# A row shift in a gated feed-forward stage: by DMA a pair ahead, in place of products on TensorE

## The chip, the cores and the metric

One Trainium2 chip, one NeuronCore. The program is one launch; its inputs and its output lie in HBM. The metric is device time in microseconds (us), the median of several executions of the same kernel. Beside them stands one execution taken by the hardware profiler, and every row below is from that one.

The engines that matter here: PE (TensorE, matrix products into PSUM; PEld is its weight load), DVE (VectorE), ACT (ScalarE), POOL (GpSimd) and SP (SyncE, which here only issues DMAs). 16 DMA engines move the bytes.

## The reference, cut to what matters

Two blocks work on 8 batches of 512 tokens with 128 features. The second block holds a six-layer local transformer, and the change lies in its feed-forward half. Each layer shifts the upper 64 features of every token one token on, both before the attention and before the feed-forward part:

```
def shift_tokens(t):
    a, s = jnp.split(t, 2, -1)
    s = jnp.pad(s, ((0, 0), (1, 0), (0, 0)))[:, :-1]
    return jnp.concatenate([a, s], -1)

def ffn_layer(x, g, bln, W1, b1, W2, b2):
    mu = x.mean(-1, keepdims=True)
    var = ((x - mu) ** 2).mean(-1, keepdims=True)
    xn = (x - mu) / jnp.sqrt(var + 1e-05) * g + bln
    hg = xn @ W1 + b1
    a, gate = jnp.split(hg, 2, -1)
    return a * jax.nn.gelu(gate, approximate=False) @ W2 + b2

for i in range(6):
    x = attn_layer(shift_tokens(x), ...) + x
    x = ffn_layer(shift_tokens(x), ...) + x
```

## The kernel before, in words

**Layout.** The stream lies in SBUF as `XL[128, 8, 5, 128]`: token `128*t + p` of batch `b` is partition `p`, slot `t + 1`; slot 0 holds zeros. To shift by one token is to take partition `p - 1` of the same slot, and for partition 0 partition 127 of the slot before.

**Order of the work.** Each engine runs its own program, written out by hand; semaphores are the only order between engines. A layer (`whole`) first runs the attention over 32 tiles (8 batches, 4 tiles each) in a software pipeline (`tiles`, `slot`): in one slot a tile is at its front (projections), the next at its middle (transposes) and a third at its back (softmax, output). The last four slots of a layer carry no new fronts after the second; the third of them is marked `order == 5`, the last `order == 4`. I call these two the tail of the attention.

Then comes the feed-forward part in four pairs: pair `p` is batch `p` (side `s = 0`) with batch `p + 4` (side `s = 1`). `layer(p, more)` on PE transposes the normalized rows `xs` of both sides (line 1587), multiplies by W1 (gate, then linear, line 1599) and by W2 (line 1612). ACT copies the transposes out with the norm's gain (line 1723) and applies the GELU (line 1731); DVE multiplies the halves (line 1904) and adds the residual (line 1914).

While pair `p` runs, the rows of pair `p + 1` are made ready. DVE copies the lower 64 features into `xs` (`copied`, line 1766); the upper 64 come shifted. PE does that in `shift` (lines 1397 and 1398): a product with a shift matrix and one with a matrix that brings partition 127 to partition 0, both of 256 columns, into a PSUM bank. ACT copies the bank into `xs` (`uppers`, line 1715). DVE then centres, POOL squares (line 1364), and DVE takes roots (`centred`, `rooted`, line 1788 `scaled`). For pair 0 the same is done in slot `order == 5` of the attention's tail: PE shifts ahead of its transposes of the softmax, ACT copies at line 1670, between its copies of those transposes (line 1666) and its copy of the transposed keys (line 1686), on which PE's line 1551 waits.

**Queues.** SP issues every DMA here, in program order. In the attention these are the windows of the values, ten DMAs a tile (lines 1268 to 1271, `VT` to `VB`). After the attention it waits for `free_attn` and loads the next layer's projections (`WQ`, 1.5 MB, and `QK`), then `WO` in four DMAs (line 170); after the feed-forward part it loads W1, W2 and the biases.

Of the kernel before, what the change touches and what calls it, by code (L numbers as in the profile page):

```python
# [15 lines left out]
P = 128  # L16
# [68 lines left out]
def program(nc, x, consts, wqkv0, wproj0, wff0, rows0, wqkv1, wo1, wqkv, wo, qkscale, w1, w2, cols, b2, out):  # L85
    with ExitStack() as outer:
# [1056 lines left out]
        with ExitStack() as ctx:  # L1143
# [16 lines left out]
            mx = sb("ls_mx", [P, H], F32, ctx)  # L1160
            rc = sb("ls_rc", [P, H], F32, ctx)
            fs = sb("ls_fs", [P, 4, 2, NT], F32, ctx)
            SW, SQ = Q[0], R[0]
            XQ = [R[0][:, (2 + s) * T:(3 + s) * T].rearrange("p (t d) -> p t d", t=NT) for s in range(2)]
            PR, PRT = Q[1][:, 0:INNER], Q[1][:, INNER:]
# [22 lines left out]
            s_so, s_mx, s_sub, s_ex = sem("local_scores"), sem("row_max"), sem("less_max"), sem("local_exp")  # L1188
            s_pt, s_pte, s_o, s_rc, s_y = sem("expT"), sem("expT_sbuf"), sem("weighted"), sem("reciprocals"), sem("out_normal")
            s_yt, s_yte, s_w, s_res = sem("out_T"), sem("outT_sbuf"), sem("attn_out"), sem("attn_residual")  # L1190
            f_sh, f_xu, f_c, f_sq, f_xn = (sems("f_" + n) for n in ("shifted", "xs_upper", "centred", "squares", "normal"))
            f_xt, f_xe, f_g, f_ge, f_a, f_u, f_w, f_rb = (sems("f_" + n) for n in (
                "transposed", "xnT_sbuf", "gate", "gelu", "linear", "product", "out", "residual"))
            f_ch = sem("f_chain")
# [57 lines left out]
            @block.sync  # L1252
            def _(sp):
                sp.wait_ge(s_zero, 5)

                def whole(l, last):
                    def slot(front, mid, back, order):
                        if front:
                            b, t, n = front
                            n, q = l * TILES + n + 1, t % 2  # L1260
                            if order == 3:
                                sp.wait_ge(s_o, n - 2)
                                sp.sem_inc(s_vo, 1)
                            sp.wait_ge(s_ve, n)
                            for e in range(2):
                                at = e * DH
                                before = VT[1 - q][P - WIN:P, e] if t else VZ[:, :, :]
                                sp.dma_start(VB[q][at:at + WIN, 0], before).then_inc(s_vb[q], 16)
                                sp.dma_start(VB[q][at + WIN:at + DH, 0], VT[q][0:WIN, e]).then_inc(s_vb[q], 16)
                                for w in range(1, NW):  # L1270
                                    sp.dma_start(VB[q][at:at + DH, w], VT[q][WIN * (w - 1):WIN * (w + 1), e]).then_inc(s_vb[q], 16)

                    def stage(b):
                        sp.wait_ge(s_xl[1], (l + 1) * PAIRS)
                        sp.sem_inc(s_vo, 1)
                        sp.wait_ge(s_xt, l * B + b)
                        sp.dma_start(xs[0][:, :, :], XL[:, b, 1:SLOTS, :]).then_inc(s_xc, 16)

                    tiles(sp, lambda: None, slot, stage, lambda b: None)
                    if not last:  # L1280
                        sp.wait_ge(free_attn, l + 1)
                        projections(sp, l + 1)
                        out_weights(sp, l + 1)
                        sp.wait_ge(free_ffn, l + 1)
                        ffn_weights(sp, l + 1)
                    else:
                        ov = out.rearrange("b (t p) d -> p b t d", p=P)
                        for p in range(PAIRS):
                            for s in range(2):
                                b = p + s * PAIRS  # L1290
                                sp.wait_ge(s_xl[s], (l + 1) * PAIRS + p + 1)
                                sp.dma_start(ov[:, b], X1[:, b * NT:b * NT + NT, :]).then_inc(s_st, 16)

                with loop(sp, 0, DEPTH - 1) as l:
                    whole(l, False)
                whole(DEPTH - 1, True)
                sp.wait_ge(s_st, 16 * B)

# [91 lines left out]

            @block.tensor
            def _(pe):
                def shift(s, at, b, done):

                    src = XL
                    o = bank(s, at)[:, 0:NT * D // 2]
                    pe.matmul(o, CT[:, C_SH:C_SH + P], src[:, b, 1:SLOTS, D // 2:D], start=True, stop=False)
                    pe.matmul(o, CT[:, C_ED:C_ED + P], src[:, b, 0:NT, D // 2:D], start=False, stop=True).then_inc(done, 1)

                def rows_up(rows, at=X_BANK):  # L1400
                    for t in range(NT):
                        ins = pe.transpose(banks(at)[:, t * P:t * P + P], rows[:, t, :], ident)
# [22 lines left out]
                def whole(l, last):  # L1425
# [58 lines left out]
                    def slot(front, mid, back, order):  # L1484
# [8 lines left out]
                            b, t, n = back  # L1493
                            n, q = l * TILES + n + 1, t % 2

                        if order == 5:
                            pe.wait_ge(s_aq, (l + 1) * TILES)
                            pe.wait_ge(s_bq, (l + 1) * TILES)
                            for a in range(2):
                                pe.wait_ge(s_res, l * TILES + (a * PAIRS + 1) * NT + 1)  # L1500
                                shift(0, 2 + a, a * PAIRS, f_sh[a])
                        if back:
                            for c in range(2):
                                pe.wait_ge(s_ex, 2 * n - 1 + c)
# [68 lines left out]

                    tiles(pe, begin, slot, lambda b: None, prep, lead, HEAD)

                    def ready(p):
                        for s in range(2):
                            pe.wait_ge(s_res, (l + 1) * TILES + 1)
                            pe.wait_ge(s_xl[s], l * PAIRS + p + PAIRS - 1)
                            shift(s, 0, p + s * PAIRS, f_sh[s])  # L1580

                    def layer(p, more):
                        m = l * PAIRS + p + 1
                        for s in range(2):
                            pe.wait_ge(f_xn[s], m)
                            for t in range(NT):
                                ins = pe.transpose(bank(s, 1)[:, t * P:t * P + P], xs[s][:, t, :], ident)
                            ins.then_inc(f_xt[s], 1)
                        if more:
                            ready(p + 1)  # L1590
                        for part, done, after in ((1, f_g, f_xe), (0, f_a, f_ge)):
                            for s in range(2):
                                if part and s == 0:
                                    pe.wait_ge(w_ffn, l * 64 + 64)
                                pe.wait_ge(after[s], m)
                                for c in range(DCH):
                                    k = P if c < DCH - 1 else DLAST
                                    at = part * DI + c * P
                                    ins = pe.matmul(bank(s, 1 + c)[0:k], WA[:, at:at + k], xsT[s][:, XO:], start=True, stop=True)  # L1599
                                ins.then_inc(done[s], 1)  # L1600
                                if not last and not more and not part and s == 0:
                                    pe.wait_ge(s_xl[0], (l + 1) * PAIRS + 1)
                                    pe.wait_ge(s_xl[1], l * PAIRS + p + PAIRS)
                                    rows_up(XL[:, 0, 1:SLOTS, :], X_EARLY)
                        for s in range(2):
                            pe.wait_ge(f_u[s], m)
                            if more:
                                pe.wait_ge(f_xu[s], m + 1)
                            for t in range(NT):
                                for c in range(DCH):  # L1610
                                    k = P if c < DCH - 1 else DLAST
                                    ins = pe.matmul(bank(s, 0)[:, t * P:t * P + P], A[s][0:k, c * T + t * P:c * T + t * P + P], WB[0:k, c, :],  # L1612
                                                    start=(c == 0), stop=(c == DCH - 1))
                            ins.then_inc(f_w[s], 1)
                            if not last and not more and s == 0:
                                first_k(l + 1)
                        if not last and not more:
                            first_q()
# [8 lines left out]
            def _(act):  # L1627
# [8 lines left out]
                def whole(l, last):  # L1636
# [5 lines left out]
                    def slot(front, mid, back, order):  # L1642
# [23 lines left out]
                                act.activation(PRT[:, c * T:c * T + T], banks(PT_BANK[c]), ACT.Copy).then_inc(s_pte, 1)  # L1666
                        if order == 5:
                            for a in range(2):
                                act.wait_ge(f_sh[a], l * PAIRS + 1)
                                act.activation(xs[a][:, :, D // 2:D], banks(2 + a)[:, 0:NT * D // 2].rearrange("p (t d) -> p t d", t=NT), ACT.Copy).then_inc(f_xu[a], 1)  # L1670
                        if front and order == 1:
                            act.wait_ge(s_q, nf)
                            act.wait_ge(s_xl[0], (l + 1) * PAIRS)
# [37 lines left out]
                    def uppers(p):  # L1711
                        m = l * PAIRS + p + 1
                        for s in range(2):
                            act.wait_ge(f_sh[s], m)
                            act.activation(xs[s][:, :, D // 2:D], bank(s, 0)[:, 0:NT * D // 2].rearrange("p (t d) -> p t d", t=NT), ACT.Copy).then_inc(f_xu[s], 1)

                    def layer(p, more):
                        m = l * PAIRS + p + 1
# [243 lines left out]
```

## Time and profile before

| | |
|---|---|
| median of 3 runs | 4312.94 us (4312.39 to 4323.16) |
| the profiled execution | 4308.45 us, its span 4306.6 us |
| mean granted TensorE clock | 0.983 |
| PE busy | 4052.7 us, 94% |
| DVE busy | 3353.2 us, 78% |
| POOL busy | 2620.8 us, 61% |
| ACT busy | 2358.7 us, 55% |
| DMA queue of the program | 216144 packets, 288.46 MB, 25.4% of 16 engines' span |

Busy shares are means over stages that differ. In the feed-forward part and in the tail of the attention one reads the timeline of each engine: when an instruction starts, how long it takes, and what it waited for.

### The profile page before, as it was taken

What the parts mean: (1) busy time and instruction counts of PE and PEld (TensorE: products, weight loads), DVE (VectorE), ACT (ScalarE), POOL (GpSimd) and SP (SyncE); (2) the same over time, 40 slices, a digit from 0 to 9 for tenths busy, and PEclk for the clock granted to TensorE, in tenths of its full rate; (3) what the DMA queues carried; (4) which work ended last, traced back from release to release, by engine and by line L of the source; (5) the groups of instructions that cost most, each with busy time, mean ns of one, the idle gap of its engine ahead of it and who ended that gap; (6) DMA issues with size and microseconds to landing.
All of it is one profiled execution on the core that took longest, in us unless ns stands there. A gap on an engine that the chain in (4) does not pass through costs nothing. (4 is left out here: it accounts for less than half of the span.)

```text
span 4306.6 us, 164017 instructions
## 1 busy us (share of the span) xinstructions
PE 4052.7 (94%) x68417; PEld 2645.7 (61%) x68417; DVE 3353.2 (78%) x5648; ACT 2358.7 (55%) x3366; POOL 2620.8 (61%) x3609
## 2 busy tenths in 40 slices
PE   4988999989999999999999999999999999999998
PEld 2554333357776577765776666767667676667665
DVE  7786888868787778886888777887778877777786
ACT  3654777745555455554555545555445555455553
POOL 5552111157875477773878737787457875477772
PEclk9998999999999999999999999999999999999999
DMA  2323111123332133321333213333123322133330
GB/s 76 86 80 79 53 53 59 51 63 78 78 83 66 50 78 80 82 65 47 80 83 78 75 32 87 81 77 78 51 64 83 77 78 72 39 76 81 80 77 21
DMA packets 216795, 298.57 MB, mean 69 GB/s; under 512 B 44241, under 2 KB 110801, under 8 KB 215377
## 3 DMA queue, kind: packets, MB, share of 16 engines
q1 hardware_dynamic: 216144, 288.46, 25.4%
q8 instruction: 583, 9.55, 0.9%
q14 instruction: 68, 0.55, 0.0%
HBM read 58.13 MB, written 14.68 MB: 17 GB/s over the span
## 5 line engine op out<-in xcount | busy, mean ns | idle before, releaser
L1657 ACT ACTIVATE ls_r<-PS 128x1024 f32<-128x1024 f32 x192 | 196.7, 1024 | 741.0 <-PE PS L1471 714.7
L1802 DVE TENSOR_TENSOR ls_a<-PS,TC 128x1024 f32<-128x1024 f32 x384 | 467.8, 1220 | 66.2 <-ACT ls_r L1657 63.6
L1812 DVE TENSOR_REDUCE ls_ss<-ls_r 128x16 f32<-128x1024 f32 x384 | 465.9, 1215 | 64.1 <-ACT ls_r L1690 64.1
L1324 POOL TENSOR_TENSOR ls_a<-ls_a,ls_q 128x1024 f32<-128x1024 f32 x192 | 453.8, 2364 | 97.0 <-DVE ls_q L1807 97.0
L1807 DVE TENSOR_TENSOR ls_q<-PS,TS 128x512 f32<-128x512 f32 x768 | 491.6, 682 | 0.0
L1347 POOL TENSOR_TENSOR ls_a<-ls_a,ls_q 128x1024 f32<-128x1024 f32 x192 | 457.0, 2380 | 2.6 <-DVE ls_a L1802 2.6
L1571 PE MATMUL PS<-WO,ls_r 128*128 128x128 f32 x3072 | 400.3, 284 | 0.5 <-ACT ls_r L1700 0.5
L1690 ACT ACTIVATE ls_r<-PS 128x1024 f32<-128x1024 f32 x186 | 190.9, 1026 | 375.6 <-PE PS L1538 375.6
L1344 POOL TENSOR_TENSOR ls_a<-ls_a,ls_rn 128x1024 f32<-128x1024 f32 x192 | 365.3, 1903 | 29.2 <-DVE ls_rn L1881 14.6
L1538 PE MATMUL PS<-WQ,ls_xsT 128*128 128x512 f32 x744 | 380.2, 635 | 0.0
L1571 PEld LDWEIGHTS PS<-WO,ls_r 128*128 128x128 f32 x3072 | 364.6, 195 | 18.2 <-ACT ls_r L1700 1.9
L1349 POOL TENSOR_TENSOR ls_a<-ls_a,ls_rn 128x1024 f32<-128x1024 f32 x192 | 365.6, 1904 | 15.0
L1471 PE MATMUL PS<-WQ,ls_xsT 128*128 128x512 f32 x744 | 367.3, 616 | 2.2 <-DVE XL L1833 1.4
L1481 PE MATMUL PS<-WQ,ls_xsT 128*128 128x512 f32 x744 | 349.6, 592 | 0.0
L1067 DVE TENSOR_REDUCE mxs<-PS 128x2 f32<-128x1024 f32 x256 | 306.0, 1221 | 46.4 <-PE PS L921 44.1
L1002 ACT ACTIVATE PT<-PS 128x512 f32<-128x512 f32 x512 | 282.0, 599 | 108.9 <-PE PS L930 102.7
L1531 PE MATMUL PS<-ls_vb,ls_q 64*32 64x65 f32 x24576 | 286.6, 226 | 34.1 <-issue 28.0
L1455 PE MATMUL PS<-ls_kT,ls_qT 64*32 64x64 f32 x24576 | 318.0, 225 | 0.0
L1819 DVE TENSOR_REDUCE ls_mx<-PS 128x8 f32<-128x512 f32 x384 | 263.4, 686 | 65.2 <-PE PS L1455 60.9
L1455 PEld LDWEIGHTS PS<-ls_kT,ls_qT 64*32 64x32 f32 x24576 | 280.3, 105 | 50.0 <-issue 43.4
L1848 DVE RECIPROCAL ls_rc<-PS 128x14 f32<-128x14 f32 x192 | 47.2, 246 | 335.5 <-PE PS L1531 335.5
L1531 PEld LDWEIGHTS PS<-ls_vb,ls_q 64*32 64x32 f32 x24576 | 259.7, 105 | 72.2 <-issue 71.9
(271 smaller groups left out, 8489.2 us busy)
## 6 DMA issues: line engine op xcount, KB each, us to landing
ls_vb<-ls_vt SPq DMA_DIRECT2D x1152, 130.0 KB
ls_vb<-ls_vt SPq DMA_DIRECT2D x672, 65.0 KB
QT<-scratch SPq DMA_DIRECT2D x576, 32.0 KB
KT<-scratch SPq DMA_DIRECT2D x576, 32.0 KB
scratch<-WQ SPq DMA_DIRECT2D x96, 128.0 KB, 1.9
ls_xs<-XL SPq DMA_DIRECT2D x42, 256.0 KB, 3.2
WQ<-wqkv SPq DMA_DIRECT2D x6, 1536.0 KB, 6.4
ls_vb<-ls_vz SPq DMA_DIRECT2D x96, 65.0 KB
```

Source lines behind the costliest of these rows:

```text
L1324: pool.tensor_tensor(a4[:, 1], a4[:, 1], b4[:, 1], ALU.add).then_inc(s_ck, 1)
L1344: pool.tensor_tensor(a4[:, 1], a4[:, 1], scale(1), ALU.mult).then_inc(s_nk, 1)
L1347: pool.tensor_tensor(a4[:, 0], a4[:, 0], b4[:, 0], ALU.add).then_inc(s_cq, 1)
L1349: pool.tensor_tensor(a4[:, 0], a4[:, 0], scale(0), ALU.mult).then_inc(s_nq, 1)
L1455: ins = pe.matmul(banks(S_BANK[a])[WIN * w:WIN * w + WIN, i * 2 * WIN:(i + 1) * 2 * WIN], qT[r, i, WIN * w:WIN * w + WIN], kT[r, i, k0:k0 ...
L1471: ins = pe.matmul(banks(K_BANK + c), rows, WQ[:, INNER + c * 512:INNER + c * 512 + 512], start=True, stop=True)
L1531: ins = pe.matmul(o[WIN * w:WIN * w + WIN, at:at + DH + 1], PRT[r, i * P + WIN * w:i * P + WIN * w + WIN], VB[q][r, w, i, :], start=True, ...
L1538: ins = pe.matmul(banks(Q_BANK + c), rows, WQ[:, c * 512:c * 512 + 512], start=True, stop=True)
L1571: ins = pe.matmul(banks(W_BANK)[:, 0:D], YT[:, i * P:i * P + P], WO[:, i, :], start=(i == 0), stop=(i == INNER // P - 1))
L1802: nc.vector.tensor_tensor(v4(A[fq])[:, a], src, tab, ALU.mult).then_inc(done, 1)
L1807: ins = nc.vector.tensor_tensor(v4(SW)[:, a, :, lo:lo + h2], src[:, :, hi:hi + h2], TS[:, ft, a, lo:lo + h2].unsqueeze(1).to_broadcast([P, ...
L1812: nc.vector.tensor_reduce(ss[:, fq, a * H:a * H + H], v4(SQ)[:, a], AX.X, ALU.add).then_inc(done, 1)
```

## The change

Two buffers `ls_up`, one for each side, take the shifted upper features. SP fills them from `XL` with two DMAs a side (partitions 1 to 127 from 0 to 126 of the same slot; partition 0 from 127 of the slot before). ACT copies from there into `xs`. PE's shift products are gone, with PE's waits ahead of them; the wait for the last pair's residual stands ahead of the W2 products now. Pair 0 is fetched in the slot `order == 5`, pair 1 after the last slot, pair 2 behind the load of the projections, pair 3 behind that of the output weights.

```
+            UP = two("ls_up", [P, NT, D // 2])
 @block.sync
+                    def uppers_down(p):
+                        for s in range(2):
+                            b = p + s * PAIRS
+                            if p:
+                                sp.wait_ge(f_xu[s], l * PAIRS + p)
+                                sp.sem_inc(s_vo, 1)
+                            sp.wait_ge(s_res, l * TILES + (b + 1) * NT + 1)
+                            sp.sem_inc(s_vo, 1)
+                            to, x = UP[s], XL[:, b, :, D // 2:D]
+                            sp.dma_start(to[1:P], x[0:P - 1, 1:SLOTS]).then_inc(f_up[s], 16)
+                            sp.dma_start(to[0:1], x[P - 1:P, 0:NT]).then_inc(f_up[s], 16)
+
                     def slot(front, mid, back, order):
+                        if order == 5:
+                            uppers_down(0)
...
                     tiles(sp, lambda: None, slot, stage, lambda b: None)
+                    uppers_down(1)
                     if not last:
                         sp.wait_ge(free_attn, l + 1)
                         projections(sp, l + 1)
+                    uppers_down(2)
+                    if not last:
                         out_weights(sp, l + 1)
+                    uppers_down(3)
+                    if not last:
                         sp.wait_ge(free_ffn, l + 1)
                         ffn_weights(sp, l + 1)
 @block.tensor
-                        if order == 5:
-                            pe.wait_ge(s_aq, (l + 1) * TILES)
-                            pe.wait_ge(s_bq, (l + 1) * TILES)
-                            for a in range(2):
-                                pe.wait_ge(s_res, l * TILES + (a * PAIRS + 1) * NT + 1)
-                                shift(0, 2 + a, a * PAIRS, f_sh[a])
...
-                        if more:
-                            ready(p + 1)
...
                             pe.wait_ge(f_u[s], m)
-                            if more:
-                                pe.wait_ge(f_xu[s], m + 1)
+                            pe.wait_ge(s_res, (l + 1) * TILES + 1)
+                            pe.wait_ge(s_xl[s], l * PAIRS + p + PAIRS)
 @block.scalar
                         if order == 5:
                             for a in range(2):
-                                act.wait_ge(f_sh[a], l * PAIRS + 1)
-                                act.activation(xs[a][:, :, D // 2:D], banks(2 + a)[...], ACT.Copy).then_inc(f_xu[a], 1)
+                                act.wait_ge(f_up[a], 32 * (l * PAIRS + 1))
+                                act.activation(xs[a][:, :, D // 2:D], UP[a][:, :, :], ACT.Copy).then_inc(f_xu[a], 1)
...
                     def uppers(p):
-                            act.wait_ge(f_sh[s], m)
+                            act.wait_ge(f_up[s], 32 * m)
```

## Rows read from the trace of the kernel before

**Rows 1.** The page, busy time of each engine (share of the span) and instructions.

```profile
PE 4052.7 (94%) x68417; PEld 2645.7 (61%) x68417; DVE 3353.2 (78%) x5648; ACT 2358.7 (55%) x3366; POOL 2620.8 (61%) x3609
```

**Rows 2.** Timeline of PE, layer 0: start us, us, engine, line, idle before it.

```profile
1378.54 1.04 PE L1587 MATMUL PS<-CT,ls_xs 128*128 128x128 f32 x8
1379.41 0.63 PE L1397 MATMUL PS<-XL,CT 128*128 x2
...
1381.17 10.46 PE L1599 MATMUL PS<-ls_xsT,WA 128*128 128x512 f32 x24
...
1409.73 5.52 PE L1612 MATMUL PS<-WB,ls_a 128*128 128x128 f32 x48
...
1433.35 1.04 PE L1587 MATMUL PS<-CT,ls_xs 128*128 128x128 f32 x8
1434.91 7.96 PE L1599 MATMUL PS<-ls_xsT,WA 128*128 128x512 f32 x18 [0.52 <-ACT ls_xsT L1723]
```

**Rows 3.** Timeline of DVE, layer 0, pair 1.

```profile
1407.37 2.06 DVE L1904 SCALAR_TENSOR_TENSOR ls_a<-PS,COL,ls_q 128x512 f32<-128x512 f32 x3
```

**Rows 4.** Timeline of ACT, layer 0: tail of the attention, then pair 0.

```profile
1357.31 0.65 ACT L1670 ACTIVATE ls_xs<-PS 128x256 f32<-128x256 f32 x2
1357.84 1.05 ACT L1686 ACTIVATE ls_kT<-PS 128x1024 f32<-128x1024 f32 x1
...
1380.52 0.38 ACT L1715 ACTIVATE ls_xs<-PS 128x256 f32<-128x256 f32 x1
...
1381.77 1.28 ACT L1731 ACT_TABLE_LOAD   x1
1383.95 1.83 ACT L1731 ACTIVATE ls_q<-PS,COL 128x512 f32<-128x512 f32 x3 [0.89 <-PE PS L1599]
```

**Rows 5.** Timeline of PE, layer 0, tail of the attention.

```profile
1360.62 1.06 PE L1551 MATMUL PS<-CT,ls_a 128*128 128x128 f32 x8 [1.48 <-POOL ls_a L1349]
...
1364.53 2.05 PE L1571 MATMUL PS<-WO,ls_r 128*128 128x128 f32 x16
...
1375.16 3.54 PE L1571 MATMUL PS<-WO,ls_r 128*128 128x128 f32 x16 [0.25 <-ACT ls_r L1700]
```

**Rows 6.** Timeline of SP (DMA issues), layer 0.

```profile
1350.58 1.88 SPq L1271 DMA_DIRECT2D ls_vb<-ls_vt  x3
1379.24 0.37 SPq L164 DMA_DIRECT2D WQ<-wqkv  x1
...
1380.34 2.85 SPq L170 DMA_DIRECT2D WO<-wo  x4
```

**Rows 7.** Stretches: window, its us, PE busy (instructions), granted clock, DMA share, GB/s.

```profile
61.00:62.00 1.00, 0.00 (x0) 1.00 0.30 95
1354.00:1356.00 2.00, 1.34 (x8) 1.00 0.03 4
...
1375.00:1378.00 3.00, 2.84 (x13) 0.50 0.00 0
...
1380.00:1385.00 5.00, 5.00 (x16) 1.00 0.92 324
1385.00:1388.00 3.00, 3.00 (x8) 1.00 0.91 181
4240.00:4242.00 2.00, 2.00 (x21) 1.00 0.45 131
```

**Rows 8.** The DMA view: packets, then issues: count, KB each, us to landing.

```profile
DMA packets 216795, 298.57 MB, mean 69 GB/s; under 512 B 44241, under 2 KB 110801, under 8 KB 215377
...
ls_vb<-ls_vt SPq DMA_DIRECT2D x1152, 130.0 KB
ls_vb<-ls_vt SPq DMA_DIRECT2D x672, 65.0 KB
QT<-scratch SPq DMA_DIRECT2D x576, 32.0 KB
KT<-scratch SPq DMA_DIRECT2D x576, 32.0 KB
...
out<-X SPq DMA_DIRECT2D x8, 256.0 KB, 2.3
```

**Rows 9.** Timeline of PE, last layer, pair 2.

```profile
4274.51 5.62 PE L1612 MATMUL PS<-WB,ls_a 128*128 128x128 f32 x48 [0.64 <-DVE ls_a L1904]
```

More of the change, by code:

```diff
@@ L1190, in program @@
             s_yt, s_yte, s_w, s_res = sem("out_T"), sem("outT_sbuf"), sem("attn_out"), sem("attn_residual")
-            f_sh, f_xu, f_c, f_sq, f_xn = (sems("f_" + n) for n in ("shifted", "xs_upper", "centred", "squares", "normal"))
+            f_up, f_xu, f_c, f_sq, f_xn = (sems("f_" + n) for n in ("uppers_landed", "xs_upper", "centred", "squares", "normal"))
             f_xt, f_xe, f_g, f_ge, f_a, f_u, f_w, f_rb = (sems("f_" + n) for n in (
@@ L1392, in _ @@
             def _(pe):
[L1393 to L1398, printed above, removed]
                 def rows_up(rows, at=X_BANK):
@@ L1574, in whole @@
                     tiles(pe, begin, slot, lambda b: None, prep, lead, HEAD)
[L1576 to L1580, printed above, removed]
                     def layer(p, more):
@@ L1668, in slot @@
                             for a in range(2):
-                                act.wait_ge(f_sh[a], l * PAIRS + 1)
-                                act.activation(xs[a][:, :, D // 2:D], banks(2 + a)[:, 0:NT * D // 2].rearrange("p (t d) -> p t d", t=NT), ACT.Copy).then_inc(f_xu[a], 1)
+                                act.wait_ge(f_up[a], 32 * (l * PAIRS + 1))
+                                act.activation(xs[a][:, :, D // 2:D], UP[a][:, :, :], ACT.Copy).then_inc(f_xu[a], 1)
                         if front and order == 1:
@@ L1713, in uppers @@
                         for s in range(2):
-                            act.wait_ge(f_sh[s], m)
-                            act.activation(xs[s][:, :, D // 2:D], bank(s, 0)[:, 0:NT * D // 2].rearrange("p (t d) -> p t d", t=NT), ACT.Copy).then_inc(f_xu[s], 1)
+                            act.wait_ge(f_up[s], 32 * m)
+                            act.activation(xs[s][:, :, D // 2:D], UP[s][:, :, :], ACT.Copy).then_inc(f_xu[s], 1)
                     def layer(p, more):
```

## The prediction

> **What bounds the kernel now.** I read the page's busy shares first: PE is busy 94% of the span [rows 1], so any product taken from PE looks like a gain. A share is a mean, though, and the change touches two places, so I went on to PE's timeline there. In the feed-forward part PE runs without a gap: the transposes of pair 0 start at 1378.54 (I call such a start T0, and T1 to T3 those of the later pairs), those of pair 3 at 1433.35, so a pair takes 54.81 / 3 = 18.27 us [rows 2]. In the attention's tail PE waits: its line 1551 stood idle for 1.48 us before 1360.62, until POOL was done [rows 5]. Then I looked at who comes second. DVE starts its products at 1407.37 with no idle time before them and ends them at 1409.43; PE's W2 products, which need them, start at 1409.73 [rows 2, 3]. PE is thus only 0.30 us ahead of being bound by DVE. In the last layer it already waits 0.64 us for it at this place [rows 9]. Last came SP's issues and the DMA view, because the shift moves there.
>
> **What is removed.** Without shift products the W1 products follow the transposes directly. Pair 3, which has none, shows the distance: 1434.91 - 1433.35 = 1.56 us; pair 0 with them has 1381.17 - 1378.54 = 2.63 [rows 2]. PE gains 1.07 us in each of three pairs. But the row preparation on DVE (add, copy, centre, roots, products) starts from the W2 products of the pair before and does not get shorter, so a pair can end only those 0.30 us earlier, perhaps 0.5 in pair 0: some 1.2 us in each of five layers, none in the last, 6 us in all. In the tail the shift products lie where PE would wait for the softmax or for POOL, and I cost their removal at nothing: their cover is that same wait of 1.48 us. Without that cover the gain would be their own length, 1381.17 - 1379.41 = 1.76 us [rows 2], 10 us in six layers. ACT's copies read SBUF in place of PSUM, and I take them as equally long.
>
> **What is added: how long one transfer takes.** A side's main DMA moves 127 partitions with 4 pieces of 256 bytes, 508 pieces. The trace has no such DMA, so I need the number of engines that share it and the price of a piece.
>
> The Trainium skill ("DMA: Bandwidth & Descriptors", section on why a DMA increments its semaphore by 16) states this as the largest number up to 16 that divides the slowest dimension of both sides, and puts a 127-partition tile on one engine. By that rule the sum is the one below; the trace agrees for 8 partitions, and no row shows 127.
>
> Price: the store of one batch (256 KB, 512 pieces of 512 bytes) keeps the 16 engines busy 0.45 x 2 us = 0.90 us, 32 pieces each, 28 ns a piece. The loads of KT and QT move 95 GB/s at a share of 0.30: 95 / 4.8 = 19.8 GB/s for each engine, 52 ns for 1024 bytes [rows 7]. The line through both gives 16 ns for 256 bytes. Bounds: 14 ns (half of 28, bytes alone) and 28 (as dear as 512). I take 18, near the line. A transfer is then 508 x 18 = 9.1 us (call it t; 7.1 to 14.2), and both sides follow each other on the same engine.
>
> **The tail.** SP issues the last windows until 1350.58 + 1.88 = 1352.46 and goes straight on to pair 0 [rows 6]; the windows' bytes are through by 1354 (share 0.03 after it) [rows 7]. Side 0 then occupies its engine to 1363.1, side 1 to 1372.2. A landing is reported some time after the last byte: a store has 2.3 us from issue to landing [rows 8], of which 0.9 are bytes, and I give half of the rest, 0.7. Side 1 is there at 1372.9. ACT took these two copies at 1357.31 and the keys behind them at 1357.84 [rows 4]. ACT works in order, so the keys wait for side 1: copy 0.33, keys 1.05, PE's line 1551 at 1374.4 in place of 1360.62. That is 13.8 us (2t - 4.4), and everything behind 1551 (queries, scores, the last output) shifts with it. PE idles meanwhile, as it did before 1375, where the granted clock was 0.50, the lower level of 1.2 GHz, and the output product took 3.54 us in place of 2.05 [rows 5, 7]. Some PE work behind the long wait will run so; I take 2 us (ends 0 and 4). Sum: 15.8 us a layer.
>
> **The pairs.** Pair 1's transfers start when ACT has copied pair 0's sides and end about 4t after 1354, at 1390.4; they are needed 2 us after the new T0 = 1394.3. They are hidden. Pair 2's are issued behind the projections, whose bytes hold all engines from T0 + 1.5 to T0 + 6.5 (share 0.92 over 1380 to 1385) [rows 6, 7]. They end at T0 + 6.5 + 2t = T0 + 24.7 and land at T0 + 25.4. ACT wants side 1 at T1 + 2.4 (from T0 to the end of line 1715's first copy is 2.36) [rows 2, 4], which is T0 + 20.2 or so. The wait stands ahead of ACT's table load and both GELUs: table 1.28, GELU 1.83, a quarter of the W1 products 2.6, DVE 2.06, W2 products 5.5, hand-overs and the copy 0.7, in all 14.0 us from the landing to the next transposes [rows 2 to 4]. So T2 = T0 + 39.4 against 36.5 before. Pair 3's go behind the output weights (2.5 us on the engines) [rows 7]: landing at T0 + 24.7 + 2.5 + 18.2 + 0.7 = T0 + 46.1, T3 = T0 + 60.1 against 54.8, 5.3 us late. The 1 us gained on PE is inside that wait. SP now waits for ACT's copies with the projections queued behind it, but the last such wait ahead of them ends with pair 0's copies, before the attention does; the output weights behind pair 2 are needed only in the next layer.
>
> **Sum.** 13.8 + 2 + 5.3 = 21.1 us a layer, 127 us in six. On the profiled execution's 4308.45 this gives 4435; the median of the runs stands 0.1% above that execution, so 4440 us, 2.9% slower. With 14 ns the tail costs 9.8 + 2 and the pairs nothing: 4308 + 6 x 11.5 = 4378, 4382 as a median. With 25 ns (t = 12.7) the tail costs 23 and pairs 2 and 3 together 21: 4577. With 28 ns pair 1 is late as well, some 56 us a layer: about 4650.
>
> **The rivals.** (a) The transfer is spread over many engines: 508 / 16 pieces of 18 ns are 0.6 us, everything lands in time, the change does what it says, and DVE takes over as the bound: 4308 - 6 = 4302, 4307 as a median. For it speaks that all large DMAs of the trace run so; against it the count for QT and KT [rows 8]. Chance 0.08. (b) The same, and DVE's preparation also moves ahead so that PE's 1.07 us count in full: 18 x 1.07 = 19 us, 4294. Against it: DVE starts its products with no idle time before them [rows 3], and the waits of the last layer [rows 9]. Chance 0.04. This one ends faster, from the point at which a transfer is under about 2 us. (c) One engine, but a piece of 256 bytes costs 25 ns or more, because short pieces pay per piece: the transfers bind every pair, 4580 to 4650. For it speaks that 512 bytes cost 28 ns, nearly no less than a fixed price would; against it that 1024 cost 52 and not 28 [rows 7]. Chance 0.16. (d) One engine, under 10 ns a piece: t of 5, the tail costs 2 x 5 - 4.4 + 1 = 6.6 us and the pairs gain 1: 4308 + 34, 4345. No row has bytes that cheap. Chance 0.04.
>
> **How the numbers follow.** The forecast (one engine, 13 to 25 ns, 4370 to 4577) has 0.68. A measurement of this kernel tells 0.3%, 13 us, from no change. Faster by more: case (b), 0.04. Within: case (a), 0.08. Slower: the forecast, (c) and (d), 0.88. The range leaves out (a), (b), (d) and the upper part of (c), 0.2 together: 4370 to 4600.
>
> **What would show it.** ACT should wait for a DMA in front of line 1670's copies in each layer, twice some 6 to 9 us, and the key copy behind it start about 15 us later than now; PE's line 1551 should wait for that copy and no more for POOL. From issue to landing side 0 should take about 10 us, side 1 nearly 20. In those stretches the DMA share should be 1/16 = 0.06 at 14 GB/s. In the pairs T1 should come after 18 us, T2 and T3 after 20 to 22. Landings after 3 us, a share far over 0.06, or an ACT that doesn't wait at line 1670 would make it wrong.

## The result, and the profile after

The changed kernel takes 4384.07 us (median of 4 runs, 4382.42 to 4388.63) where the kernel before took 4314.65 (4 runs, 4312.39 to 4323.16): a ratio of 1.0165, 95% interval 1.0152 to 1.0178. It is slower by some 70 us. The prediction said slower, 4440 us in a range of 4370 to 4600: the sign and the range hold the result, the size is 56 us too large. The profiled execution took 4382.42 us with a span of 4380.6 and a mean granted clock of 0.974.

The page of the changed kernel: busy time of each engine (share of the span) and instructions; then the packets, and the two new kinds of DMA.

```profile
PE 4040.2 (92%) x68225; PEld 2630.1 (60%) x68225; DVE 3351.8 (77%) x5648; ACT 2360.1 (54%) x3366; POOL 2620.3 (60%) x3609
DMA packets 241613, 304.87 MB, mean 70 GB/s; under 512 B 69057, under 2 KB 135617, under 8 KB 240193
...
ls_up<-XL SPq DMA_DIRECT2D x48, 127.0 KB
ls_up<-XL SPq DMA_DIRECT2D x48, 1.0 KB
```

PE is busy for 12.5 us less than in [rows 1] and the span is 74 us longer, so the question is where an idle PE appeared. The 48 new pairs of DMAs added 69057 - 44241 = 24816 short packets to those of [rows 8].

The timeline of SP, layer 0 (start us, us, engine, line), then that of ACT in the same stretch and in pair 1 of the feed-forward part (idle time before it and its releaser in brackets):

```profile
1353.73 0.86 SPq L1267 DMA_DIRECT2D ls_up<-XL  x1
1354.63 6.45 SPq L1268 DMA_DIRECT2D ls_up<-XL  x1
1361.28 0.75 SPq L1267 DMA_DIRECT2D ls_up<-XL  x1
1362.08 6.57 SPq L1268 DMA_DIRECT2D ls_up<-XL  x1
```

```profile
1363.18 0.42 ACT L1669 ACTIVATE ls_xs<-ls_up 128x256 f32<-128x256 f32 x1 [3.59 <-DMA ls_up<-XL]
1370.74 0.42 ACT L1669 ACTIVATE ls_xs<-ls_up 128x256 f32<-128x256 f32 x1 [7.14 <-DMA ls_up<-XL]
1371.06 1.01 ACT L1685 ACTIVATE ls_kT<-PS 128x1024 f32<-128x1024 f32 x1
...
1414.33 0.42 ACT L1714 ACTIVATE ls_xs<-ls_up 128x256 f32<-128x256 f32 x1 [1.68 <-DMA ls_up<-XL]
```

ACT takes the two sides of pair 0 at 1363.18 and 1370.74, each when its DMA lands, and the keys stand behind them (lines 1670 and 1686 before are 1669 and 1685 now). In [rows 4] the two copies began at 1357.31 and the keys at 1357.84. The last line is the other wait that was forecast, pair 2's side 1: it is there, 1.68 us long.

PE in the same layer (line 1551 is now 1558, the transposes of a pair are in line 1588):

```profile
1372.12 1.97 PE L1558 MATMUL PS<-CT,ls_a 128*128 128x128 f32 x8 [9.77 <-ACT ls_kT L1685]
...
1392.14 1.04 PE L1588 MATMUL PS<-CT,ls_xs 128*128 128x128 f32 x8
...
1410.26 1.04 PE L1588 MATMUL PS<-CT,ls_xs 128*128 128x128 f32 x8
...
1428.62 1.04 PE L1588 MATMUL PS<-CT,ls_xs 128*128 128x128 f32 x8
...
1446.91 1.04 PE L1588 MATMUL PS<-CT,ls_xs 128*128 128x128 f32 x8
```

PE idles for 9.77 us in front of line 1558 where it idled for 1.48 in [rows 5], and no longer waits for POOL there but for ACT's keys. Behind it the pairs follow each other after 18.12, 18.36 and 18.29 us, 54.77 in all, where [rows 2] had 54.81. So the tail of the attention got longer, and the pairs stayed as they were.

The same over all layers, from the waits (who, whose line, for whom: us, times, longest):

```profile
ACT ls_xs L1669 <- DMA ls_up<-XL: 64.9, 12, 7.1
...
PE PS L1558 <- ACT ls_kT L1685: 59.7, 6, 10.6
```

To sum it up I measured each layer from the start of the last score-mask products ahead of line 1558 (call it S; PE's line 1461 with selb, 1448 before) to line 1558 and to T0, and took the mean of six. S to line 1558 (1551 before) went from 9.82 to 19.82 us, +10.0; line 1558 to T0 from 17.88 to 19.91, +2.0. Together 12.0 us a layer, 72 us in six, of the 74 us between the two spans.

Stretches of the tail in the changed kernel (window, its us, PE busy (instructions), granted clock, DMA share, GB/s):

```profile
1358.00:1360.00 2.00, 2.00 (x10) 0.50 0.08 18
1362.00:1372.00 10.00, 0.35 (x34) 0.62 0.08 18
1372.00:1374.00 2.00, 1.88 (x9) 0.50 0.08 18
```

While ACT waits, the DMA engines move 18 GB/s, a tenth and less of what the large loads of [rows 7] move, and when PE's work returns at 1372 the granted clock is 0.50, the level of 1.2 GHz: line 1558 needs 1.97 us where 1551 needed 1.06.

### The profile page after: what moved, and what is told of

Same layout as the page of the kernel before. It is cut to its first block, busy times and chain, and to the rows that moved or that the text cites. A ratio compares the mean times of both kernels' runs of the same rounds, so it can differ in the third digit from the quotient of the medians.

```text
span 4380.6 us, 163757 instructions
## 1 busy us (share of the span) xinstructions
PE 4040.2 (92%) x68225; PEld 2630.1 (60%) x68225; DVE 3351.8 (77%) x5648; ACT 2360.1 (54%) x3366; POOL 2620.3 (60%) x3609
## 2 busy tenths in 40 slices
DMA packets 241613, 304.87 MB, mean 70 GB/s; under 512 B 69057, under 2 KB 135617, under 8 KB 240193
## 4 chain that ended last, share of the span: by engine, by line
PE 65%; SPq 5%; DVE 3%; DMA 2%; issue 2%; ACT 1%; POOL 0%; DVEq 0%; ACTq 0%; POOLq 0%
PE PS L1545 8%; PE PS L1578 8%; PE PS L1484 8%; PE PS L1468 7%; PE PS L1494 7%; PE PS L1538 6%; PE PS L1513 4%; PE PS L1567 4%; PE PS L1558 4%; PE PS L1522 4%; SPq L1268 3%; DMA ls_up<-XL 2%; PE PS L1598 2%; PE PS L1611 2%; PE PS L1461 1%
## 5 line engine op out<-in xcount | busy, mean ns | idle before, releaser
L1364 POOL TENSOR_TENSOR ls_a<-ls_a,ls_rn 128x1024 f32<-128x1024 f32 x192 | 365.4, 1903 | 29.2 <-DVE ls_rn L1880 14.6
```

## The experiments

Main theory: each side's 127 partitions run on one DMA engine, pair 0's two transfers follow each other there, and ACT's keys wait for the second. Rivals: the pairs lose something as well; the number of engines has nothing to do with it; the lower clock is the larger part.

**e1: the same bytes over many engines.** The main DMA is split into 112 and 15 partitions, nothing else is changed.

```diff
-sp.dma_start(to[1:P], x[0:P - 1, 1:SLOTS]).then_inc(f_up[s], 16)
+sp.dma_start(to[1:113], x[0:112, 1:SLOTS]).then_inc(f_up[s], 16)
+sp.dma_start(to[113:P], x[112:P - 1, 1:SLOTS]).then_inc(f_up[s], 16)
...
-act.wait_ge(f_up[a], 32 * (l * PAIRS + 1))
+act.wait_ge(f_up[a], 48 * (l * PAIRS + 1))
...
```

> Theory: the 127-partition DMA runs on one engine, and that alone makes the change slow; DVE's preparation of the next pair takes over as the bound of a pair as soon as the transfer is hidden. Split into 112 + 15 + 1 partitions a side lands within 4 us of its issue, ACT doesn't wait in the attention's tail, the tail is as long as before, and a pair takes 17.9 to 18.2 us: 4302 to 4312 us. Rival A (SP's long issues or the short pieces themselves are the cost, not the number of engines): SP still needs over 6 us for a side, 4360 to 4385. Rival B (DVE doesn't bind): pairs of 17.2 us, 4290 to 4296.

Measured: 4317.9 us against 4310.65, ratio 1.0017 (1.0008 to 1.0026). Almost the whole loss is gone with the shape of the transfer. Its packets, and ACT at the same place:

```profile
DMA packets 243052, 304.88 MB, mean 71 GB/s; under 512 B 70496, under 2 KB 137056, under 8 KB 241632
...
1357.79 0.41 ACT L1670 ACTIVATE ls_xs<-ls_up 128x256 f32<-128x256 f32 x1
1358.37 0.42 ACT L1670 ACTIVATE ls_xs<-ls_up 128x256 f32<-128x256 f32 x1 [0.17 <-DMA ls_up<-XL]
```

But the kernel is 7 us slower than before, not 4 us faster, and that is no matter of transfers. PE in its tail, then three stretches of it:

```profile
1354.82 0.67 PE L1514 MATMUL PS<-CT,ls_q 128*128 128x128 f32 x4 [2.07 <-ACT ls_q L1662]
```

```profile
1354.00:1356.00 2.00, 0.67 (x4) 0.83 0.16 29
1356.00:1358.00 2.00, 1.85 (x9) 0.50 0.33 65
1358.00:1360.00 2.00, 2.00 (x85) 0.50 0.08 18
```

Where the shift products had been, PE now idles for 2.07 us, and the granted clock falls to 0.50 within the first of these stretches. The clock records of the other five layers have such a fall at this place too; those of the kernel before have none there. S to T0 takes 28.95 us against 27.70 before, 1.25 us a layer, 7.5 us in six: as much as the loss. That became a theory to be tested (e7).

**e2 and e3: one part alone.** e2 makes pair 0 in the tail by products again and leaves pairs 1 to 3 to the DMA of the changed kernel; e3 does the converse.

```diff
# e2, SP and PE
-                        if order == 5:
-                            uppers_down(0)
...
+                            for a in range(2):
+                                pe.wait_ge(s_res, l * TILES + (a * PAIRS + 1) * NT + 1)
+                                shift(0, 2 + a, a * PAIRS, f_sh[a])
# e3, SP and PE
-                    uppers_down(1)
...
-                    uppers_down(2)
...
-                    uppers_down(3)
...
+                        if more:
+                            ready(p + 1)
...
```

> Pair 0 is shifted by products in the tail again, pairs 1 to 3 by the one-engine DMA. Theory: the whole loss lies in the tail, 12 us a layer, and the pairs neither gain nor lose: 4384 - 72 = 4312, within 4 us of the kernel before. Rival (the pairs lose too, since pair 2 and pair 3 land after ACT wants them): 10 us or more above before, up to 4345.

> The converse: only pair 0 is shifted by the one-engine DMA, pairs 1 to 3 by products. Theory: all of the loss is here, 4380 to 4390. Rival (the pairs lose too): 4350 or less.

Measured: e2 4310.28 us, ratio 0.9998 (0.9989 to 1.0007); e3 4380.66 us, ratio 1.0162 (1.0147 to 1.0178), both against 4310.65. The loss belongs to pair 0 in the tail, all of it. e2 also shows that three of four pairs without shift products on PE gain nothing that can be measured.

**e4: the suspected cost twice.** Pair 0's main DMA is issued twice for each side, first into a buffer that nobody reads.

```diff
+                            if not p:
+                                sp.dma_start(UX[s][1:P], x[0:P - 1, 1:SLOTS]).then_inc(f_up[s], 16)
...
```

> As the changed kernel, but pair 0's main DMA of each side goes out twice, the first time into a buffer that nobody reads. Theory: each transfer is 508 pieces of 14.6 ns = 7.4 us on one engine, and PE's line 1558 waits for the second side: two more transfers, 14.9 us a layer more, 4384 + 89 = 4473 (4460 to 4485). Rival (the loss is a fixed price of the wait, such as the low clock or a start-up, and the bytes overlap): 4384 to 4420.

Measured: 4471.03 us, ratio 1.0373 (1.0357 to 1.0389), 87 us above the changed kernel. ACT's two copies there:

```profile
1368.45 0.42 ACT L1672 ACTIVATE ls_xs<-ls_up 128x256 f32<-128x256 f32 x1 [11.22 <-DMA ls_up<-XL]
1383.09 0.42 ACT L1672 ACTIVATE ls_xs<-ls_up 128x256 f32<-128x256 f32 x1 [14.22 <-DMA ls_up<-XL]
```

The sides are 14.64 us apart, 7.3 for each of the two transfers between them, against 7.56 in the changed kernel. 87 us in six layers are 14.5 a layer, twice 7.3, and S to T0 grows from 39.73 to 54.39 us, 14.7 a layer: in the tail a transfer's time counts in full.

**e7: PE kept busy where the products were.** e1 with the four shift products left at their old place, into banks that nobody reads.

```diff
+                        if order == 5:
+                            pe.wait_ge(s_aq, (l + 1) * TILES)
+                            pe.wait_ge(s_bq, (l + 1) * TILES)
+                            for a in range(2):
+                                pe.wait_ge(s_res, l * TILES + (a * PAIRS + 1) * NT + 1)
+                                shift(0, 2 + a, a * PAIRS, f_sh[a])
```

> As e1_spread, but the four shift products of pair 0 stay in the tail at their old place, into a bank that nobody reads. Theory: e1_spread is 0.17% slower than before because PE, without these products, stands idle for 2 us there and its granted clock falls to 0.50 for 6 us, 1.1 us a layer; with them the clock stays at 1.00 and the time is that of before: ratio 0.9990 to 1.0005. Rival (the three DMAs, or ACT's copies from SBUF, cost it): 1.0015 or more, as e1_spread.

Measured: 4313.82 us against 4314.05, ratio 1.0001 (0.9992 to 1.0011). The stretches in which e1 ran at the lower clock (e7's layer 0 is 2 to 3 us earlier than e1's):

```profile
1350.00:1354.00 4.00, 3.21 (x34) 1.00 0.45 106
...
1354.00:1356.00 2.00, 2.00 (x92) 1.00 0.30 61
1356.00:1358.00 2.00, 0.89 (x68) 1.00 0.17 36
1358.00:1360.00 2.00, 1.54 (x14) 1.00 0.22 43
```

The clock stays at 1.00 at this place, in all six layers, S to T0 takes 28.02 us in place of 28.95, and the loss of e1 is gone, though PE has more to do. (The two intervals, from 1.0008 and up to 1.0011, just overlap; it is the clock and S to T0 that tell the two kernels apart.) So the four products in the tail, some 2 us of work, were worth more done than not done.

**e5 and e5b: the clock kept through the long wait.** The changed kernel with products of 512 columns, into a bank that nobody reads, ahead of line 1558: nine of them in e5, thirteen in e5b.

```diff
+                            for i in range(9):      # e5b: range(13)
+                                pe.matmul(banks(2 + i % 2), ident, WQ[:, 0:512], start=True, stop=True)
```

> As the changed kernel, but PE runs nine products of 512 columns in the tail's long wait, ahead of line 1558, into a bank that nobody reads. Theory: of the 11.9 us that a layer's tail is longer, 9.8 are the wait for the second transfer and 2.1 are products behind it at the granted clock of 0.50; with PE kept busy the clock is 1.00 when the keys come, line 1558's group takes 1.1 us in place of 2.0, and six layers give back 12 us: about 4372 (4367 to 4377). Rival (the slow products hide behind ACT, POOL or DVE): 4381 to 4386.

> As e5_clock_kept with 13 products in place of 9, since the nine were over 3.5 us before the keys came and the granted clock was 0.50 again. Theory: with some 11 us of products the clock is still 1.00 when line 1558 starts, its group takes 1.1 us, and the tail gives back about 2 us a layer against the changed kernel, less what an overrun of the products costs (up to 0.6): 4370 to 4377, ratio 1.0135 to 1.015. Rival (low clock hides behind other engines): ratio 1.016 or more with line 1558's group at 1.1 us.

Measured: e5 4378.39 us against 4314.05, ratio 1.0151 (1.0137 to 1.0165); e5b 4378.95 against 4310.91, ratio 1.0164 (1.0148 to 1.0180). PE in layer 0, first of e5, then of e5b:

```profile
1359.88 7.99 PE L1565 MATMUL PS<-WQ,CT 128*128 128x512 f32 x18
1371.39 1.74 PE L1558 MATMUL PS<-CT,ls_a 128*128 128x128 f32 x8 [3.52 <-ACT ls_kT L1690]
```

```profile
1362.33 11.43 PE L1565 MATMUL PS<-WQ,CT 128*128 128x512 f32 x26
1373.59 1.04 PE L1558 MATMUL PS<-CT,ls_a 128*128 128x128 f32 x8
```

In e5 the products of layer 0 end 3.5 us too early, and line 1558 still runs at the lower clock there. In the other five layers it takes 1.09 to 1.10 us, but the stretch of lower clock at the end of the tail then lasts past T0, and pair 0 takes 19.1 us in place of 18.1 in four of the first five layers. What the tails gained (S to T0 39.08 us in place of 39.73, 3.9 us in six layers) the pairs lost again but for half a microsecond, and the total missed the 4367 to 4377 that the theory gave. In e5b the products reach up to line 1558, which takes 1.04 us (1.09 in one layer) in place of 1.97. From 1558 to T0 e5b needs 18.10 us on the mean of six layers, against 19.91 in the changed kernel and 17.88 before: the 2.0 us of the sum are the clock's. They did not become time in full, as the thirteen products overran the landing and line 1558 started 0.97 us later. What remains, 0.8 us a layer or 5 us in all, is within what the runs scatter. The ratio of 1.0164 lies at the rival's mark (1.016 or more) and not at the theory's (1.0135 to 1.015), but its interval holds a part of both and overlaps that of the changed kernel: the total decides nothing, and what speaks for the clock is the time from 1558 to T0.

**e8: what the idea is worth when its transfers land in time.** e2 with split transfers for pairs 1 to 3 (as in e1), and with the copy of the lower half moved from DVE to ACT in these pairs.

```diff
+                            act.activation(xs[s][:, :, 0:D // 2], XL[:, p + s * PAIRS, 1:SLOTS, 0:D // 2], ACT.Copy)
...
-                            copied(p + 1)
...
```

> As e2_tail_products, with the transfers of pairs 1 to 3 spread (112 + 15 + 1 partitions) and the copy of the lower 64 features of these pairs moved from DVE to ACT. Theory: a pair's length is set by the loop of DVE's preparation and PE's W2 products, not by PE's busy time; without DVE's copies (1.6 us with its waits) DVE starts 0.6 us earlier, PE's freed time counts, and a pair takes 17.2 to 17.6 us: 12 to 17 us in all, 4294 to 4299, ratio 0.996 to 0.9972. Rival (PE or ACT sets the length): within 3 us of before.

Measured: 4304.22 us (4295.35 to 4308.27) against 4314.05, ratio 0.9976 (0.9966 to 0.9986), faster than both kernels, and a little short of the 0.996 to 0.9972 that was expected. The transposes of pairs 1 to 3 of layer 0, with the W1 and W2 products of pair 1, and DVE behind the copy:

```profile
1395.36 1.04 PE L1600 MATMUL PS<-CT,ls_xs 128*128 128x128 f32 x8
1396.92 10.54 PE L1610 MATMUL PS<-ls_xsT,WA 128*128 128x512 f32 x24 [0.52 <-ACT ls_xsT L1735]
1407.47 5.62 PE L1623 MATMUL PS<-WB,ls_a 128*128 128x128 f32 x48
1412.93 1.04 PE L1600 MATMUL PS<-CT,ls_xs 128*128 128x128 f32 x8
...
1430.51 1.04 PE L1600 MATMUL PS<-CT,ls_xs 128*128 128x128 f32 x8
```

```profile
1397.49 0.69 DVE L1784 TENSOR_REDUCE ls_fs<-ls_xs 128x4 f32<-128x512 f32 x1 [1.02 <-ACT ls_xs L1727]
```

A pair takes 17.57 us, 0.69 less than before, and the W2 products start with no idle time before them. Of PE's 1.07 us 0.69 came once DVE was relieved as well; with the split transfers alone a pair was no shorter (e1). A run with DVE's copy moved and PE's products kept was not made; it could hardly have gained, as PE has no gap in these pairs of [rows 2]. Over the layers the pairs give back 0.35 + 0.69 + 0.69 = 1.73 us in five and 2.0 in the last, 10.6 us; the ratio says 10.3. What holds the rest, 0.4 us a pair, is not shown: DVE now waits 1.02 us for the copy on ACT, and PE, whose only idle time in a pair is 0.52 us ahead of W1, is again close to its own limit.

## Why the prediction was right, and where it was wrong

**One engine.** Right, and now counted: 24816 = 48 x (512 + 1 + 4) packets. On 16 engines it would be 48 x 532. This agrees with the rule in the Trainium skill ("DMA: Bandwidth & Descriptors", section on why a DMA increments its semaphore by 16), the largest number up to 16 that divides the slowest dimension of both sides: for 127 it is 1, and for the 112 and 15 partitions of e1 it is 16 and 15, as counted.

**The price of a piece: the term that was mis-sized.** The prediction took 18 ns and t = 9.1 us. Side 1 came 7.56 us behind side 0 (7.3 in e4): 14.4 to 14.9 ns, t of 7.3 to 7.6. The 18 came from shares of busy time, and those don't give the pace of one engine. In the wait the share is 0.08, and 0.08 x 16 = 1.28 engines, though one is at work. The packet records of the changed kernel's trace show why: of its 24576 pieces of 256 bytes 23520 took 18 ns each, as the prediction had it, but the next piece started 14 ns after (the median; 14.6 on the mean), while the one before was still under way. So 18 ns was right for the length of a piece and wrong for the distance from one to the next, and the sum needs the distance. The bytes say the same: 508 x 256 bytes at 17 to 18 GB/s are 7.2 to 7.6 us. In [rows 7] 95 GB/s at a share of 0.30 was turned into 19.8 GB/s for an engine by the same division; whether that is too low as well no run shows.

**The tail.** The chain of waits was right: ACT waits twice, the keys behind it, PE's line 1551 behind them. With t = 7.5 the prediction's 2t - 4.4 gives 10.6 us; measured 10.0. The lower clock was put at 2 us; measured 2.0, and e5b shows that it is the clock. That the size fits is luck, as the 2 was picked between ends of 0 and 4. The bound with 14 ns, 4382 us, is next to the result of 4384; its own terms, 9.8 + 2, are 11.8 and not the 11.5 that it multiplies, which makes 4384.

**The pairs.** Put at +5.3 us; measured 0. This follows from the same term. Side 1 of pair 2 was to land at T0 + 6.5 + 2t + 0.7: with 7.5 that is T0 + 22.2, and it was copied at 1414.33 - 1392.14 = T0 + 22.19. Adding the 14.0 us to the next transposes, T2 is T0 + 36.2, before the 36.5 that PE needs anyway. So ACT's wait of 1.68 us is there and costs nothing. The difference between forecast and result, 127 - 72 = 55 us in six layers, is 3.8 a layer in the tail and 5.3 in the pairs.

**PE's gain.** Put at 6 us by a slack of 0.30 us between DVE's end and PE's start [rows 2, 3]. Nearly all of it was no slack. In e1, where PE has no shift products to do, DVE and PE stand like this (of DVE's six, the first three end after about half of the 4.04 us):

```profile
1408.12 4.04 DVE L1904 SCALAR_TENSOR_TENSOR ls_a<-PS,COL,ls_q 128x512 f32<-128x512 f32 x6
```

```profile
1410.46 5.62 PE L1612 MATMUL PS<-WB,ls_a 128*128 128x128 f32 x48 [0.77 <-DVE ls_a L1904]
```

DVE's first half ends at 1408.12 + 2.02 = 1410.14, and PE, idle for 0.77 us, starts 0.32 later. So most of the 0.3 us is what the hand-over takes: in e1's first five layers it is 0.24 to 0.29 us from the end of DVE's third product. In [rows 2, 3] PE was less than 0.1 us ahead of being bound by DVE. Its pairs in e1 run at 18.07, 18.33 and 18.32 us, with the products 18.29, 18.26 and 18.26: a gain of 0.2 in pair 0 and none behind it (layer 0; in layer 2 pair 0 took 19.1 us, at the lower clock).

**The removal in the tail, costed at nothing.** Wrong, though hidden here. The cover was a wait of 1.48 us, and PE was off the path; but an idle PE has a price of its own, which e1 shows and e7 takes away: 1.25 us a layer by the lower clock. In the changed kernel it vanishes in the longer wait. For this, and for the 6 us of PE's gain that were not there, the rival with a spread transfer was too low: e1 took 4318 us where it gave 4307.

## What to carry to other kernels

Price a DMA by the engines that its shape gives it and by the bytes a second of one engine (here 17 GB/s for pieces of 256 bytes), and lay its landing against the first instruction that is queued behind the wait for it: 127 partitions in one DMA cost some 70 us, and in DMAs of 112 and 15 some 7, which were the clock's and not the transfer's (e1, e7). Before taking work off the engine with the largest share, look at the engine that it hands over to: PE's products were free as long as DVE set the pace, and their removal came to be worth something only when a DVE copy moved as well (e8). Where work is taken off PE in a stretch with waits, look at the granted clock behind it.

## What the runs showed of the hardware

A small DMA can hold SP for long. The second issue of each side is 1 KB, and SP stood at it for 6.45 us, while the main DMA's pieces ran on their one engine. In e1 the same issue (line 1269), behind that of the 15 partitions, took 0.72 us:

```profile
1352.95 1.01 SPq L1268 DMA_DIRECT2D ls_up<-XL  x1
1354.01 0.72 SPq L1269 DMA_DIRECT2D ls_up<-XL  x1
```

Side 1's transfer was queued behind it on SP and lost nothing: its first piece started at 1362.68, when side 0's last had started at 1362.66. An idle time of 2.07 us on PE between small groups of products was followed by a granted clock of 0.50 in e1, and some 2 us of unread products in its place kept it at 1.00 in e7. ACT's copy of 128 x 256 takes 0.42 us from SBUF where it took 0.38 from PSUM; two in a row take 0.71 against 0.65 [rows 4].
